# Deeper rings for values and residuals in the last image of a criss-cross attention kernel

**Profile.** One profiled execution on the slowest core, in us unless ns is written; L12 is line 12 of the kernel. 1 busy time (PEld: TensorE's weight loads), 2 busy tenths in 40 slices (PEclk: granted clock), 3 DMA queues, 4 the chain that ended last, 5 costly groups with the idle time before them and its releaser, 6 DMA issues.

```text
span 4443.9 us, 101687 instructions
## 1 busy us (share of the span) xinstructions
PE 3845.2 (87%) x33072; PEld 2494.2 (56%) x33072; DVE 2583.5 (58%) x4191; ACT 1878.1 (42%) x4339; POOL 1337.3 (30%) x1359
## 2 busy tenths in 40 slices
PE   7997999979998799987999789987989979998666
PEld 3455555655555555565555555555555655556565
DVE  4555656655566566665566656555656656666433
ACT  3544444444444444444444444444444444444221
POOL 0004222432234322242222522224222332224424
PEclk9985999769996799968999599995999869997555
DMA  4542888638894499836899279981889638994589
GB/s 127 155 121 68 275 278 278 193 112 268 275 287 156 142 279 291 273 108 187 282 286 283 71 237 290 287 251 44 277 274 288 209 94 275 283 289 144 169 249 287
DMA packets 1064983, 971.31 MB, mean 219 GB/s; under 512 B 68048, under 2 KB 990160, under 8 KB 1064400
## 3 DMA queue, kind: packets, MB, share of 16 engines
q1 hardware_dynamic: 963024, 813.17, 59.4%
q10 hardware_dynamic: 101376, 151.01, 10.7%
HBM read 633.61 MB, written 330.30 MB: 217 GB/s over the span
## 4 chain that ended last, share of the span: by engine, by line
PE 29%; DMA 24%; DVE 12%; issue 11%; SPq 9%; POOL 8%; ACT 7%; POOLq 0%; ACTq 0%; DVEq 0%
DMA res<-in_x 11%; PE bank L836 10%; PE bank L873 8%; PE bank L903 7%; DMA v_slot<-v_dram 7%; DMA row_st<-row_exp_dram 4%; DVE xl L630 4%; POOL kept L404 3%; SPq L301 2%; POOL kept L426 2%; DVE v_st L637 2%; ACT row_st L480 2%; DMA out<-kept 2%; DVE x_amax L612 2%; PE bank L899 2%
## 5 line engine op out<-in xcount | busy, mean ns | idle before, releaser
L426 POOL TENSOR_TENSOR kept<-res,kept 128x384 f32<-128x384 f32 x768 | 860.7, 1125 | 2326.3 <-DMA res<-in_x 1668.7
L836 PE MATMUL bank<-wv_hi,xh 128*128 128x512 f16 x2304 | 890.4, 386 | 0.0
L836 PE MATMUL bank<-wv_lo,xh 128*128 128x512 f16 x2304 | 885.2, 384 | 0.0
L836 PE MATMUL bank<-wv_hi,xl 128*128 128x512 f16 x2304 | 884.4, 384 | 0.0
L637 DVE SCALAR_TENSOR_TENSOR v_st<-bank,v_st 128x512 f16<-128x512 f32 x576 | 395.2, 686 | 769.7 <-ACT v_st L487 768.7
L873 PE MATMUL bank<-colw_hi,v_slot 96*128 96x96 f16 x6144 | 550.9, 217 | 154.0 <-ACT kept L496 99.3
L873 PE MATMUL bank<-roww_hi,v_slot 96*128 96x96 f16 x6144 | 537.8, 215 | 136.1 <-DMA v_slot<-v_dram 112.8
L873 PEld LDWEIGHTS bank<-colw_hi,v_slot 96*128 96x128 f16 x6144 | 470.1, 104 | 277.1 <-ACT kept L496 140.3
L660 DVE TENSOR_SCALAR kept<-bank,u_col,gbv 128x384 f32<-128x384 f32 x384 | 348.8, 929 | 472.6 <-PE bank L873 343.7
L487 ACT ACTIVATE v_st<-bank 128x512 f16<-128x512 f32 x576 | 347.4, 603 | 643.8 <-PE bank L836 641.1
L496 ACT ACTIVATE kept<-bank,gbv,u_col 128x384 f32<-128x384 f32 x384 | 372.5, 999 | 498.7 <-PE bank L873 280.9
(11 more groups left out here) (115 smaller groups left out, 5477.9 us busy)
## 6 DMA issues: line engine op xcount, KB each, us to landing
v_slot<-v_dram SPq DMA_DIRECT2D x1536, 192.0 KB, 4.2
x_ring<-in_x ACTq DMA_DIRECT2D x192, 768.0 KB, 7.1
v_dram<-v_st SPq DMA_DIRECT2D x576, 256.0 KB, 4.6
res<-in_x SPq DMA_DIRECT2D x768, 192.0 KB, 5.0
out<-kept SPq DMA_DIRECT2D x768, 192.0 KB, 5.0
row_exp_dram<-row_st SPq DMA_DIRECT2D x192, 144.0 KB, 4.7
row_st<-row_exp_dram SPq DMA_DIRECT2D x192, 144.0 KB, 2.1
x_ring<-in_wvT SPq DMA_DIRECT2D x1, 1024.0 KB, 5.7
```

The costliest lines, as they stand in the source:

```text
L426: pool.tensor_tensor(kept[:, j * BL:(j + 1) * BL], res[:, j % RR, :], kept[:, j * BL:(j + 1) * BL], ALU.add).then_inc(s_out, 1)
L836: last = pe.matmul(v_ps[(b * GR + j) % 2], v[:, b % 2, c, j * P:(j + 1) * P], w[:, c, :], start=c == 0 and i == 0, stop=c == CH - 1 and i ...
```

**Old kernel.**

- time, median of 3 runs: 4449.99 us (4442.51 to 4461.28)
- profiled execution, its own time: 4445.73 us
- its span: 4443.9 us
- TensorE matmul busy: 3845.2 us (87%)
- VectorE, ScalarE, GpSimd busy: 2583.5, 1878.1, 1337.3 us
- DMA: 971.31 MB, mean 219 GB/s
- averages of the last image: from about 4160 us to the end

**Task.**

```python
q = jnp.einsum('nchw,oc->nohw', x, wq) + bq[None, :, None, None]
k = jnp.einsum('nchw,oc->nohw', x, wk) + bk[None, :, None, None]
v = jnp.einsum('nchw,oc->nohw', x, wv) + bv[None, :, None, None]
e_row = jnp.einsum('ncyx,ncyi->niyx', q, k)
e_col = jnp.einsum('ncyx,ncix->niyx', q, k)
e_col = jnp.where(diag, NEG, e_col)
attn = jax.nn.softmax(jnp.concatenate([e_row, e_col], axis=1), axis=1)
a_row, a_col = (attn[:, :w], attn[:, w:])
out = jnp.einsum('niyx,ncyi->ncyx', a_row, v) + jnp.einsum('niyx,ncix->ncyx', a_col, v)
return gamma * out + x
```

**Modification.** For the last image alone the values go through a ring of 16 slots and the residuals through one of 8. The slots lie in the room of `qk_all` and `x_ring`, which are no longer read then. The first 16 value loads and the first 8 residual loads are issued in the last image's `weights`, behind the column energies and ahead of the row exponentials from the third on; before, four value loads stood there. Each step then issues the value load 16 steps on, and each store is followed by the residual load 8 results on, also across the border of a group. The arithmetic is the same.

```diff
@@ -33,6 +33,8 @@
 RR = 4
 COL_SLOTS = 2
 ROW_SLOTS = 4
+VT = 16
+RT = 8
 STEPS = 2 * NB
 PER_IMAGE = CH * STEPS
 SEED = 1
@@ -135,6 +137,13 @@
         k_col = [nc.alloc_sbuf_tensor_at(f"k_col{i}", [CQ, BL], F32, offset=V_IN + (2 + i) * BL * 4)
                  for i in range(2)]
 
+
+        QK_ALL, X_RING = nc.lookup_mloc(qk_all).addr, nc.lookup_mloc(x_ring).addr
+        v_last = [nc.alloc_sbuf_tensor_at(f"v_last{i}", [S, L, 2, P], F16, offset=QK_ALL + i * L * 2 * P * 2)
+                  for i in range(VT)]
+        res_last = [nc.alloc_sbuf_tensor_at(f"res_last{i}", [P, BL], F32, offset=X_RING + i * BL * 4)
+                    for i in range(RT)]
+
         col_exp = kept[0:S, :]
         kept_by_col = kept[:, :].rearrange("p (y x) -> p x y", x=S)
         row_weight = [res[0:S, i, :] for i in range(2)]
@@ -223,6 +232,8 @@
         s_rwlo = sem("roww_lo_ready")
 
         s_vin = [sem(f"v_loaded{i}") for i in range(VR)]
+        s_vlast = [sem(f"last_v_loaded{i}") for i in range(VT)]
+        s_reslast = [sem(f"last_residual_loaded{i}") for i in range(RT)]
         s_resin = [sem(f"residual_loaded{i}") for i in range(RR)]
         s_bmm = sem("average_ready")
         s_cevA = sem("col_average_even_kept")
@@ -287,6 +298,30 @@
                 lines = (v_rows if row else v_cols)[k, g, :, j * L:(j + 1) * L, :]
                 sp.dma_start(v_slot[j % VR][:, :, :, :].rearrange("p l h c -> p l (h c)"), lines)\
                     .then_inc(s_vin[j % VR], 16)
+
+            def load_v_last(t):
+
+                g, row, j = t // STEPS, t % STEPS >= NB, t % NB
+                if t >= VT:
+                    sp.wait_ge(s_bmm, (N - 1) * PER_IMAGE + t + (SEED - VT + 1))
+                lines = (v_rows if row else v_cols)[N - 1, g, :, j * L:(j + 1) * L, :]
+                sp.dma_start(v_last[t % VT][:, :, :, :].rearrange("p l h c -> p l (h c)"), lines)\
+                    .then_inc(s_vlast[t % VT], 16)
+
+            def load_res_last(n):
+                if n >= RT:
+                    sp.wait_ge(s_out, (N - 1) * (CH * NB) + (SEED + n - RT + 1))
+                sp.dma_start(res_last[n % RT][:, :], x_chunk[N - 1, n // NB, n % NB]).then_inc(s_reslast[n % RT], 16)
+
+            def step_last(t):
+                g, row, j = t // STEPS, t % STEPS >= NB, t % NB
+                if t + VT < PER_IMAGE:
+                    load_v_last(t + VT)
+                if row:
+                    for i in ([j - 2] if 2 <= j else []) + ([j - 1, j] if j == NB - 1 else []):
+                        store_out(N - 1, g, i)
+                        if g * NB + i + RT < CH * NB:
+                            load_res_last(g * NB + i + RT)
 
             def load_res(k, g, j):
                 if g == 0 and j < RR:
@@ -330,7 +365,7 @@
                 if b == NB - 1:
                     store_row_exp(m, b)
 
-            def weights(k):
+            def weights(k, more):
                 for i in range(2):
                     sp.wait_ge(s_rst[i], k * (16 * NB // 2) + 16 * NB // 2)
                     alone(sp)
@@ -347,21 +382,26 @@
                     alone(sp)
                 sp.wait_ge(s_ec, k * NB + NB)
                 alone(sp)
-                for j in range(VR):
-                    load_v(k, 0, False, j)
+                if more:
+                    for j in range(VR):
+                        load_v(k, 0, False, j)
+                else:
+                    for t in range(VT):
+                        load_v_last(t)
+                    for n in range(RT):
+                        load_res_last(n)
                 for i in range(2, NB):
                     load_row_exp(i)
 
             for b in range(NB):
                 project(0, b, [[], [], [], []])
             with sp.Fori(1, N) as m:
-                weights(m - 1)
+                weights(m - 1, True)
                 for b, g, row, js in slots():
                     project(m, b, quarters([(m - 1, g, row, j) for j in js]))
-            weights(N - 1)
-            for b, g, row, js in slots():
-                for j in js:
-                    step(N - 1, g, row, j)
+            weights(N - 1, False)
+            for t in range(PER_IMAGE):
+                step_last(t)
             for s in s_ost:
                 sp.wait_ge(s, 16 * (SEED + N * CH * NB // RR))
 
@@ -426,15 +466,21 @@
                 pool.tensor_tensor(kept[:, j * BL:(j + 1) * BL], res[:, j % RR, :], kept[:, j * BL:(j + 1) * BL],
                                    ALU.add).then_inc(s_out, 1)
 
+            def step_last(n):
+                at = slice(n % NB * BL, (n % NB + 1) * BL)
+                pool.wait_ge(s_reslast[n % RT], 16 * (n // RT + 1))
+                alone(pool)
+                pool.wait_ge(s_rsum, (N - 1) * (CH * NB) + (SEED + n + 1))
+                pool.tensor_tensor(kept[:, at], res_last[n % RT][:, :], kept[:, at], ALU.add).then_inc(s_out, 1)
+
             with pool.Fori(1, N) as m:
                 weights(m - 1)
                 for b, g, row, js in slots():
                     for j in js:
                         step(m - 1, g, row, j)
             weights(N - 1)
-            for b, g, row, js in slots():
-                for j in js:
-                    step(N - 1, g, row, j)
+            for n in range(CH * NB):
+                step_last(n)
 
         @block.scalar
         def _(act):
@@ -851,7 +897,7 @@
                                      k_low[:, line], start=True, stop=True)
                 last.then_inc(s_er, 1)
 
-            def step(k, g, row, j):
+            def step(k, g, row, j, last=False):
                 if g == 0 and not row and j == 0:
                     pe.wait_ge(s_cwlo, k * NB + NB)
                     pe.wait_ge(s_rwlo, k * NB + NB)
@@ -864,15 +910,19 @@
                     col_kept(pe, k, g, j - 3)
                 elif g > 0:
                     pe.wait_ge(s_rsum, k * (CH * NB) + (SEED + (g - 1) * NB + j + NB - 2))
-                used = (g * STEPS + (NB if row else 0) + j) // VR
-                pe.wait_ge(s_vin[j % VR], k * (16 * PER_IMAGE // VR) + 16 * (used + 1))
+                t = g * STEPS + (NB if row else 0) + j
+                if last:
+                    pe.wait_ge(s_vlast[t % VT], 16 * (t // VT + 1))
+                    v = v_last[t % VT]
+                else:
+                    pe.wait_ge(s_vin[j % VR], k * (16 * PER_IMAGE // VR) + 16 * (t // VR + 1))
+                    v = v_slot[j % VR]
                 hi, lo = (roww_hi, roww_lo) if row else (colw_hi, colw_lo)
-                v = v_slot[j % VR]
                 for r in range(L):
                     for i, (half, a) in enumerate(((0, hi), (0, lo), (1, hi))):
-                        last = pe.matmul(b_ps[j % 3][:, r * S:(r + 1) * S], v[:, r, half, :], a[:, j * L + r, :],
-                                         start=i == 0, stop=i == 2)
-                last.then_inc(s_bmm, 1)
+                        mm = pe.matmul(b_ps[j % 3][:, r * S:(r + 1) * S], v[:, r, half, :], a[:, j * L + r, :],
+                                       start=i == 0, stop=i == 2)
+                mm.then_inc(s_bmm, 1)
 
             def project(m, b, parts):
                 project_qk(m, b)
@@ -949,7 +999,7 @@
             weights(N - 1, False)
             for b, g, row, js in slots():
                 for j in js:
-                    step(N - 1, g, row, j)
+                    step(N - 1, g, row, j, True)
 
 
 # ---- launch: one core; the host only lays the weights out with the input channel first ----
```

**Outcome.** Faster: a run takes 0.82% less time than it did.

The changed kernel takes 4412.87 us in the median of 6 runs (4404.37 to 4421.31), the kernel before 4449.13 us (4440.65 to 4461.28): a ratio of 0.9918, 95% interval 0.9895 to 0.994, or 36 us less. The profiled execution has a span of 4405.7 us against 4443.9.

A forecast was written before the change was run, and what follows sets the result against it. Row passes were taken as bound by transferred bytes, column passes by TensorE. Savings of 11 us (first three row passes), 17 us (last) and 1 us (columns) sum to 29 us, 0.65%: 4421 us, between 4405 and 4438.

The forecast's parts named there:

- The column passes lose 1 us, they are held by TensorE: Last image's column passes: TensorE sets their pace, so only a few short waits for values go, 1 us.
- The first three row passes save 11 us: First three row passes: 72 transfers each, 14.2 MB at 331 GB/s, 45.5 us against 50, 49.5 and 48.
- Only bytes set the row passes: Row passes: transfers at 331 GB/s in mid-pass are bound by bytes more than by the four-deep rings.
- The last row pass takes 32 instead of 48.9 us: Last row pass: keeps 24 stores, 16 residuals, 8 values, 9.4 MB, 28.5 us, 32 with tail; saves 17 us.
- It is won by moving 4.7 MB into the idle weight stretch: Weight stretch, only 61 GB/s flowing: takes 16 value and 8 residual loads, about 14 us, at no cost there.
- The way to the other side: Group boundaries: stores land behind more loads, each waits some 8 us longer; about 4455 us; slower by over 0.5% given 0.03.

**Why the prediction came out near, and which steps of it failed.**

The forecast was 4421 us with a range of 4405 to 4438; measured were 4412.9 us, 36 us less than before where 29 were forecast. The direction and the range held, but the sum came near by luck, through errors that cancel in large part. It was 1 us for the column passes, 11 for the first three row passes and 17 for the last one; measured were 30 us less, 5 us more and 12.5 us less.

In what follows the stretch is the part from the first column result of the last image to the end: 281.7 us before and 244.1 us after, in one profile of each. A column pass is counted from the first to the last result that ScalarE writes in a group, and a row pass from there to the next group's first.

**The main cause is the depth of the value ring, through the column passes.** With 4 value slots and the residual ring left at 8, the kernel took 4443.2 us (0.9986 of before, interval 0.9966 to 1.0007): the gain was gone. With 16 value slots and 4 residual slots it kept most of it, 0.9939. Four slots hold a column step to a value load's round trip: the issue, a landing in 2.6 to 2.9 us and the products of the step (about 0.9 us at half clock), shared by four steps, is by this estimate close to 1 us a step; the 96 column steps with four slots took 91.2 us, 0.95 us each. With 16 slots the four column passes sum to 62.7 us instead of 93.0, 0.65 us a step. That the loads are what held them was shown by leaving out the value loads of the column steps with four slots kept: the column passes took 64.1 us instead of 91.2, and the kernel 0.99 of before (interval 0.9852 to 0.9948).

**"The column passes lose 1 us, they are held by TensorE" was wrong; they lost 30 us.** The figure behind it was read right and understood wrong. TensorE was 18.3 of 20 us busy in such a pass, but at a granted clock of 0.50, that is 1.2 GHz, and at that clock a step takes about as long as a quarter of the round trip. A busy engine at half clock is no proof that the engine is the limit. In the kernel before, the clock rose in a column pass at 4239 us, the steps outran the loads, a wait came and the clock fell again: 0.98, 0.87, 0.50 in three stretches of 2 us. Value loads make up 38% of the chain that ended last there. The rows show it (stretch and its length; busy time and instructions of TensorE's matmuls, its weight loads, VectorE, ScalarE, GpSimd; granted clock, DMA share, GB/s): in the first, near full clock, TensorE is busy for only 1.40 of 2 us. The line ahead of them gives the shares of that chain from 4233 to 4260 us.

```profile
by line: PE bank L873 47.0%; DMA v_slot<-v_dram 38.0%; DMA out<-kept 6.9%; ACT kept L496 3.7%; DVE kept L660 3.4%; issue 2.7%; SPq L297 1.8%; SPq L288 1.5%; ACTq L239 0.1%
```

```profile
4239.00:4241.00 2.00, 1.40 (x28) 1.16 (x26) 0.92 (x1) 1.44 (x2) 0.00 (x0) 0.98 0.73 225
4241.00:4243.00 2.00, 1.05 (x21) 0.94 (x18) 0.92 (x1) 0.30 (x1) 0.00 (x0) 0.87 0.70 216
4243.00:4245.00 2.00, 2.00 (x29) 2.00 (x27) 0.66 (x1) 0.99 (x1) 0.00 (x0) 0.50 0.41 115
```

After the change the clock goes to full some 3 to 8 us into a column pass and stays there to its end; in this one after about 5 us:

```profile
4228.00:4230.00 2.00, 2.00 (x30) 2.00 (x28) 1.01 (x2) 1.01 (x1) 0.00 (x0) 0.53 0.56 143
4230.00:4232.00 2.00, 1.93 (x46) 1.78 (x43) 1.28 (x3) 1.77 (x2) 0.00 (x0) 1.00 0.74 225
4232.00:4234.00 2.00, 2.00 (x46) 1.81 (x44) 1.85 (x2) 1.54 (x3) 0.00 (x0) 1.00 0.69 224
```

The Trainium skill's "TensorE: Matmul & The Clock Gate", Part 1, has it that the halved clock is the default state and activity releases it. The trace agrees in the passes above, and not in the last column pass of the kernel with four value slots: there TensorE was busy without a gap in the profile from 4394 to 4406 us and the granted clock stayed at 0.50. Why it was not granted more there stays open. How the 30 us divide into waits and low clock differs from pass to pass: in that one TensorE was busy for 20.7 of 22.3 us at 0.50, so nearly all is clock, and in the kernel before, from 4233.6 to 4258.1 us, for 18.8 of 24.5 us at 0.64.

**"The first three row passes save 11 us" was wrong; they took 5 us more** (142.1 us before, 147.4 after). The reasoning that they are bound by transfers was right: the DMA share was 1.06 to 1.08. The rate was right too, 311 to 335 GB/s where 331 was taken. The bytes were mis-sized. The sum gave such a pass 14.2 MB, with the column pass ahead of it still moving all of its 24 loads; the profile gives 332 GB/s times 48.5 us = 16.1 MB in the first, against 307 GB/s times 47.8 us = 14.7 MB before. A column pass of 15 us moves 2.9 to 3.4 MB instead of 4.1 to 4.3, and what it no longer gets through lands in the row pass behind it. So the higher rate was spent on more bytes, and these passes did not get shorter. That they got 5 us longer is not shown to come from the deeper value ring: with 4 value slots and 8 residual slots they took 146.1 us, with 4 of both 148.4.

**"Only bytes set the row passes" was half right.** With the row values read in pieces of 2 KB instead of 512 B (and from other addresses, which was not separated), and the same number of bytes, the row passes fell from 181.4 to 164.7 us and the time to 0.9874 of before. Where the loads were nearly all row values in short pieces the full queue moved 242 GB/s, and where values alone came in pieces of 2 KB it moved 282. These are the DMA views of the changed kernel from 4232 to 4240 us and, below it, of the kernel with long pieces from 4244 to 4250 us.

```profile
DMA packets 3560, 1.94 MB, mean 242 GB/s; under 512 B 157, under 2 KB 3432, under 8 KB 3560
...
q1 hardware_dynamic: 3560, 1.94, 103.7%
```

```profile
DMA packets 956, 1.69 MB, mean 282 GB/s; under 512 B 137, under 2 KB 137, under 8 KB 955
...
q1 hardware_dynamic: 955, 1.68, 100.4%
```

By these two rates the 18.9 MB of row values take an estimated 11 us less. In mid-pass, where residuals and results move along with the values, it was 351 and 366 GB/s; why such a mixture is quicker than values alone stays open. The deeper value ring moves most row values forward into the column pass, which takes short pieces out of the middle of the row pass (331 GB/s there before, 351 after) but puts them at its start. The Trainium skill's "DMA: Bandwidth & Descriptors", section "Why small descriptors are slow (HBM only)", names a fixed cost for each packet of a transfer. By its three cycles beside 16 for 512 B and 64 for 2 KB, an estimate for short pieces is 16/19 over 64/67 = 0.88 of the rate of long ones. The trace is near it, with 242 against 282 GB/s, 0.86.

**"The last row pass takes 32 instead of 48.9 us" was right in kind and a little large:** 34.0 us against 46.5 by one cut, 12.5 us saved instead of 17, with 313 GB/s times 34.0 us = 10.6 MB moved where the sum had 9.4. It needs both rings: with 4 value slots it took 42.9 us, with 4 residual slots 41.7.

**"It is won by moving 4.7 MB into the idle weight stretch" held in small part.** With 20 of those 24 loads issued just ahead of the averages, the ratio was 0.9917 against 0.9918; the stretch grew by 7.3 us in the profile, all in the first group. What is carried from group to group by deep rings counts more than where the first loads stand. That these loads cost the weights next to nothing held: from the first product of the column energies to the first product of the averages it took 115.4 us with them, 115.3 us before and 114.7 us with the loads issued late.

**The way to the other side**, group borders waiting some 8 us longer for the last store, was real. From GpSimd's last result of a group to ScalarE's next column result, which waits for that store, it was 2.0 to 2.4 us before and 10.1 to 10.6 us after. It did not turn the gain into a loss, since the transfers ran on in that time: 369 GB/s from 4216 to 4224 us, some of it the next group's loads. With 4 residual slots this wait was 3.6 us and the kernel was none the faster for it (0.9939).

**What to carry to other kernels.**

Divide the round trip of a ring's load (issue, landing, use) by its slots before calling an engine the limit of a stage, and above all when that engine is busy at half clock: at full clock it may need half the time and be held by the ring. A stage that gets faster stops moving as many bytes, and if its neighbour is bound by transfers, those bytes are paid there; sum the bytes over the whole cycle and not for one pass. Look at the piece size of each load as well as its bytes: here row values in pieces of 2 KB instead of 512 B, at equal bytes, were worth 15 us of the stretch, 40% of what the whole change brought. Compare rates only between stretches that move the same kind of load.

**What the runs showed that was not expected.**

- The 16 DMA engines were full at three rates: 242 GB/s with row values alone in 512 B pieces, 282 GB/s with values alone in 2 KB pieces, and 351 to 366 GB/s in mid-pass, with residuals and results among the values.
- TensorE stayed at half clock through 12 us in which it was busy for nearly all of the time (4394 to 4406 us with four value slots), and rose to full clock after 4 to 9 us in column passes that had no loads to wait for.
- With deep rings a group's last store lets the next group begin only 10 us after the last result, where it was 2 us, and the kernel is faster all the same, because the transfers that fill that time are needed anyway.
- The early issue of 20 loads, 7.3 us in one profile of the last stretch, made no difference between the medians that stands out: ratios of 0.9918 with it and 0.9917 without. Single times of one kernel lie up to 40 us apart, so a part of 7 us can be looked for in the stretch and not in the time, and one profile does not prove it.
